# A twelve-stage decoder kernel: inputs loaded in quarters, the context turned in l0_xattn, the output stored per quarter, semaphores set back inside the next norm, and a new split of the ssm products

### What is the reference?

```python
x = x + _L0_attn_ref(_layernorm(x, axis=-1), ...)
x = x + _L0_xattn_ref(32, 64, 256, L0_xattn_w, L0_xattn_u, _layernorm(x, axis=-1), ctx_2048)   # the wkv scan; v is ctx_2048
x = x + _L0_ffn_ref(_layernorm(x, axis=-1), ...)
x = x + _L1_attn_ref(_layernorm(x, axis=-1), ...)
x = x + _L1_xattn_ref(_layernorm(x, axis=-1), ctx_2048, ...)
x = x + _L1_ffn_ref(_layernorm(x, axis=-1), ...)
x = x + _L2_attn_ref(_layernorm(x, axis=-1), ...)      # the ssm scan, below
x = x + _L2_xattn_ref(_layernorm(x, axis=-1), mask_Bx1xSxS_fk0, ctx_2048, ...)
x = x + _L2_ffn_ref(_layernorm(x, axis=-1), ...)
x = x + _L3_attn_ref(_layernorm(x, axis=-1), ...)      # the delta rule
x = x + _L3_xattn_ref(_layernorm(x, axis=-1), ctx_2048, ...)
x = x + _L3_ffn_ref(_layernorm(x, axis=-1), ...)       # 32 experts, 6 of them per token
return x

# in _L2_attn_ref, for each of 512 channels and 16 states:
h = dA_t * h + dBu_t
y = jnp.einsum('bdn,bn->bd', h, C_t)
```

### What does the change do?

x is loaded in four quarters with a semaphore each, and the first norm waits for each quarter as it reaches it. The context is no longer turned in the loading block: its four quarters go to two buffers of l0_xattn that are not in use yet, TensorE turns them at the start of that stage's body, and ScalarE copies them to core_CT after its first copy there. The blocks that cleared semaphores are gone: a stage's semaphores go on a list that SyncE clears at the start of the next norm's block. The norm's own seven semaphores live for the whole kernel and count on. In the last stage each quarter of x is stored once it is added; one block at the end clears what is left. In the ssm stage 80 of the 256 products are pooled, where 96 were (12 of 16 in the first half of a quarter and 8 of 16 in the second, where both had 12), and the jobs D2 and D3 of the first quarter move from ahead of the units to the places that O has in later quarters.

```diff
@@ -55,8 +55,8 @@
 class Scope:
-    def __init__(self, nc, ctx, tag):
-        self.nc, self.ctx, self.tag = nc, ctx, tag
+    def __init__(self, nc, g, ctx, tag):
+        self.nc, self.g, self.ctx, self.tag = nc, g, ctx, tag
     def sb(self, name, shape, dt=F32):
         return self.ctx.enter_context(self.nc.sbuf_tensor(f"{self.tag}_{name}", shape, dt))
...
@@ -66,88 +66,54 @@
     def sem(self, *names):
         s = [self.ctx.enter_context(self.nc.semaphore(f"{self.tag}_{n}")) for n in names]
-        self.ctx.callback(self.zero, s)
+        self.ctx.callback(self.retire, s)
         return s[0] if len(s) == 1 else s
-    def zero(self, sems):
-        with self.nc.Block() as block:
-            @block.sync
-            def _(sp):
-                for sem in sems:
-                    sp.sem_clear(sem)
+    def retire(self, sems):
+        self.g.used = self.g.used + sems
 class Core:
     pass
-def load_resident(nc, g, x, ctx2048, ident):
+def load_resident(nc, g, x, ident):
+    xv = x.rearrange("(t b) s d -> (b s) t d", b=BPT)
+    with nc.Block() as block:
+        @block.sync
+        def _(sp):
+            sp.dma_start(g.ident[:, :], ident).then_inc(g.x_loaded[0], 16)
+            for i in range(NCH):
+                sp.dma_start(g.X[:, i * TPC:(i + 1) * TPC, :], xv[:, i * TPC:(i + 1) * TPC, :]).then_inc(g.x_loaded[i], 16)
+        @block.gpsimd
+        def _(pool):
+            pool.memset(g.ones[:, :], 1.0)
+            pool.memset(g.eps[:, :], LN_EPS)
+def layer_norm(nc, g, tag, step=1, turned=True, early=None):
+    awaited, g.awaited = g.awaited, None
     with ExitStack() as ctx:
-        s = Scope(nc, ctx, "load")
-        cx = s.sb("cx", [P, TPC, D])
-        pt = [s.ps(f"pt{c}", [P, CH]) for c in range(DC)]
-        x_loaded, cx_loaded, cx_free, t_ready, t_free = s.sem("x_loaded", "cx_loaded", "cx_free", "t_ready", "t_free")
-        xv = x.rearrange("(t b) s d -> (b s) t d", b=BPT)
-        cv = ctx2048.rearrange("(t b) s d -> (b s) t d", b=BPT)
-        with nc.Block() as block:
-            @block.sync
-            def _(sp):
-                sp.dma_start(g.ident[:, :], ident).then_inc(x_loaded, 16)
-                sp.dma_start(g.X[:, :, :], xv).then_inc(x_loaded, 16)
-                sp.sem_inc(cx_free, 1)
-                with nc.sync.Fori(0, NCH) as i:
-                    sp.wait_ge(cx_free, 1)
-                    sp.sem_inc(cx_free, -1)
-                    sp.dma_start(cx[:, :, :], cv[:, bass.ds(i * TPC, TPC), :]).then_inc(cx_loaded, 16)
-            @block.tensor
-            def _(pe):
-                pe.wait_ge(x_loaded, 32)
-                pe.sem_inc(t_free, 1)
-                with nc.tensor.Fori(0, NCH) as i:
-                    pe.wait_ge(cx_loaded, 16)
-                    pe.sem_inc(cx_loaded, -16)
-                    pe.wait_ge(t_free, 1)
-                    pe.sem_inc(t_free, -1)
-                    for c in range(DC):
-                        for j in range(TPC):
-                            mm = pe.transpose(pt[c][:, j * P:(j + 1) * P], cx[:, j, c * P:(c + 1) * P], g.ident[:, :])
-                    mm.then_inc(t_ready, 1)
-            @block.scalar
-            def _(act):
-                with nc.scalar.Fori(0, NCH) as i:
-                    act.wait_ge(t_ready, 1)
-                    act.sem_inc(t_ready, -1)
-                    act.sem_inc(cx_free, 1)
-                    act.activation(g.CT[:, 0, bass.ds(i * CH, CH)], pt[0][:, :], ACT.Copy)
-                    act.activation(g.CT[:, 1, bass.ds(i * CH, CH)], pt[1][:, :], ACT.Copy).then_inc(t_free, 1)
-            @block.gpsimd
-            def _(pool):
-                pool.memset(g.ones[:, :], 1.0)
-                pool.memset(g.eps[:, :], LN_EPS)
-def layer_norm(nc, g, tag, step=1, turned=True, early=None):
-    with ExitStack() as ctx:
-        s = Scope(nc, ctx, f"ln{tag}")
+        s = Scope(nc, g, ctx, f"ln{tag}")
+        n0, n1 = g.norms * NCH, g.turns * NCH
+        g.norms, g.turns = g.norms + 1, g.turns + (1 if turned else 0)
+        used, g.used = g.used, []
         st = s.sb("st", [P, NT, 6])
         mv = s.sb("mv", [P, NT, 2])
         rs = s.sb("rs", [P, NT])
         nm = s.sb("nm", [P, NT])
         pt = s.ps("pt", [P, NCH, DC, CH])
-        stats_ready, rstd_ready, nm_ready, xd_ready, xa_ready, t0_ready, t1_ready = s.sem(
-            "stats_ready", "rstd_ready", "nm_ready", "xd_ready", "xa_ready", "t0_ready", "t1_ready")
+        stats_ready, rstd_ready, nm_ready, xd_ready, xa_ready, t0_ready, t1_ready = g.norm_sems
         with nc.Block() as block:
             @block.sync
             def _(sp):
+                for sem in used:
+                    sp.sem_clear(sem)
                 if early is not None:
                     early(sp)
...
@@ -155,6 +121,8 @@
             def _(dve):
                 def stats(i):
+                    if awaited is not None:
+                        dve.wait_ge(awaited[i], 32 if i == 0 else 16)
                     for t in range(i * TPC, (i + 1) * TPC):
                         dve.bn_stats(st[:, t, :], g.X[:, t, :])
                     dve.drain()
...
@@ -164,14 +132,14 @@
                 def normal(i):
                     tiles, t = slice(i * TPC, (i + 1) * TPC), i * TPC
-                    dve.wait_ge(rstd_ready, i + 1)
+                    dve.wait_ge(rstd_ready, n0 + i + 1)
                     dve.scalar_tensor_tensor(nm[:, tiles], mv[:, tiles, 0], -1.0, rs[:, tiles], ALU.mult, ALU.mult).then_inc(nm_ready, 1)
                     dve.tensor_scalar(g.XN[:, t, :], g.X[:, t, :], mv[:, t, 0:1], rs[:, t:t + 1],
                                       ALU.subtract, ALU.mult).then_inc(xd_ready, 1)
                 def copy(i):
                     if turned:
-                        dve.wait_ge(t1_ready, i + 1)
+                        dve.wait_ge(t1_ready, n1 + i + 1)
                         dve.tensor_copy(g.XT[:, 1, i * CH:(i + 1) * CH], pt[:, i, 1, :])
                 stats(0)
...
@@ -741,23 +709,30 @@
 def l0_xattn(nc, g, a):
     with ExitStack() as ctx:
-        s = Scope(nc, ctx, "wkv")
+        s = Scope(nc, g, ctx, "wkv")
         wu = s.sb("wu", [P, 2, DC])
+        tv, qb = s.sb("tv", [P, TOK]), s.sb("qb", [P, TOK + 1])
         loaded = s.sem("loaded")
+        cx_loaded = [s.sem(f"cx{i}_loaded") for i in range(NCH)]
+        cxv = a["ctx_2048"].rearrange("(t b) s d -> (b s) t d", b=BPT)
+        cx = [t.rearrange("p (n d) -> p n d", d=D) for t in (tv[:, 0:TOK // 2], tv[:, TOK // 2:TOK], qb[:, 1:TOK // 2 + 1],
+                                                              qb[:, TOK // 2 + 1:TOK + 1])]
         def early(sp):
             sp.dma_start(wu[:, :, :], a["wkv_wu"]).then_inc(loaded, 16)
+            for i in range(NCH):
+                sp.dma_start(cx[i], cxv[:, i * TPC:(i + 1) * TPC, :]).then_inc(cx_loaded[i], 16)
         layer_norm(nc, g, "0x", early=early)
         xn = g.XN[:, :, :].rearrange("p a b -> p (a b)").rearrange("p (n t) -> p n t", t=TOK)
         om, op, no, a2, e2 = [[s.sb(f"{n}{c}", [P, TOK]) for c in range(DC)] for n in ("om", "op", "no", "a2", "e2")]
         e1 = [xn[:, c, :] for c in range(DC)]
-        ws, tv = s.sb("ws", [P, TOK]), s.sb("tv", [P, TOK])
-        pb, qb = s.sb("pb", [P, TOK + 1]), s.sb("qb", [P, TOK + 1])
+        ws = s.sb("ws", [P, TOK])
+        pb = s.sb("pb", [P, TOK + 1])
         pt = s.ps("pt", [P, DC, NCH, CH])
-        (max_ready, prev_ready, decay_ready, own_ready, prior_ready, exp_ready, exp1_ready, den_ready, rcp_ready, yT_ready,
+        (ct_ready, ct_done, max_ready, prev_ready, decay_ready, own_ready, prior_ready, exp_ready, exp1_ready, den_ready, rcp_ready, yT_ready,
          t_ready) = s.sem(
-            "max_ready", "prev_ready", "decay_ready", "own_ready", "prior_ready", "exp_ready", "exp1_ready", "den_ready",
+            "ct_ready", "ct_done", "max_ready", "prev_ready", "decay_ready", "own_ready", "prior_ready", "exp_ready", "exp1_ready", "den_ready",
             "rcp_ready", "yT_ready", "t_ready")
         by_batch = lambda t: t[:, 0:TOK].rearrange("p (b t) -> p b t", t=S)
         with nc.Block() as block:
...
@@ -791,6 +766,8 @@
                 def sums(c):
                     v = g.CT[:, c, :]
                     dve.wait_ge(exp_ready, c + 1)
+                    if c == 0:
+                        dve.wait_ge(ct_done, 1)
                     dve.tensor_tensor(tv[:, :], e2[c][:, :], v, ALU.mult)
                     dve.tensor_tensor_scan(qb[:, 1:TOK + 1], a2[c][:, :], e2[c][:, :], 0.0, ALU.mult, ALU.add)
                     dve.drain()
...
@@ -849,7 +826,15 @@
                     act.drain()
                     act.activation(om[c][:, :], om[c][:, :], ACT.Exp, scale=-1.0).then_inc(rcp_ready, 1)
+                def context():
+                    for k in range(NCH * DC):
+                        i, c = k // DC, k % DC
+                        act.wait_ge(ct_ready, k + 1)
```

(89 more changed lines are left out.)

### What did one profiled run look like?

The page is one execution under the profiler, slowest core; times in us unless marked ns, Lnnn a source line. Parts: engine busy times, 40 slices in busy tenths (PEclk is TensorE's granted clock), DMA queues, the critical chain, the costliest instruction groups (busy, mean ns, idle before and its releaser), DMA issues. The chain is left out here.

```text
span 5045.6 us, 146638 instructions
## 1 busy us (share of the span) xinstructions
PE 4220.6 (84%) x62162; PEld 2741.5 (54%) x62170; DVE 3221.9 (64%) x5995; ACT 2132.3 (42%) x3776; POOL 1429.9 (28%) x1561
## 2 busy tenths in 40 slices
PE   5706776677776886997999999999999999779998
PEld 4604654323324664444676767676666767445554
DVE  4797653778887776844677767777777777531111
ACT  3436442644443554323554545454454555321110
POOL 0100100088894220000333333333333333112222
PEclk9958897888888998998999999999999999889999
DMA  1000000033331000000000000000000000031111
GB/s 48 1 25 10 1 12 19 29 108 120 121 132 62 1 0 26 26 0 20 10 12 12 12 12 12 12 12 12 14 12 12 12 12 3 8 115 50 48 50 47
DMA packets 66826, 157.66 MB, mean 31 GB/s; under 512 B 12562, under 2 KB 25877, under 8 KB 65685
## 3 DMA queue, kind: packets, MB, share of 16 engines
q1 hardware_dynamic: 66228, 148.92, 8.8%
HBM read 146.26 MB, written 2.62 MB: 30 GB/s over the span
## 5 line engine op out<-in xcount | busy, mean ns | idle before, releaser
L2385 POOL TENSOR_TENSOR dn_eb<-dn_ee,dn_cc 128x512 f32<-128x512 f32 x64 | 66.7, 1042 | 1263.8 <-DVE dn_cc L2499 1263.8
L2917 DVE TENSOR_TENSOR moe_hh<-moe_si,moe_pu 128x512 f32<-128x512 f32 x104 | 71.4, 688 | 450.1 <-PE moe_pu L2806 443.9
L1673 POOL TENSOR_TENSOR ssm_ub<-ssm_dtu,ssm_bcn 128x512 f32<-128x512 f32 x256 | 319.0, 1270 | 27.3 <-DVE ssm_ph L1732 24.7
L2103 PE MATMUL dn_bA<-core_XT,dn_w 128*128 128x512 f32 x512 | 267.6, 647 | 50.4 <-issue 45.6
L2429 DVE SCALAR_TENSOR_TENSOR core_XN<-dn_bA,dn_w,core_XN 128x504 f32<-128x504 f32 (+2 forms) x384 | 280.7, 731 | 28.8 <-ACT core_XN L2276 9.5
L1634 ACT ACTIVATE ssm_da<-core_XN,ssm_al 128x504 f32<-128x504 f32 x256 | 174.0, 683 | 264.9 <-DVE ssm_ph L1732 145.3
L2850 ACT ACTIVATE moe_si<-moe_pg 128x512 f32<-128x512 f32 x104 | 62.1, 597 | 467.4 <-PE moe_pg L2806 467.4
L2869 POOL TENSOR_TENSOR moe_hw<-moe_hh,moe_cb 128x512 f32<-128x512 f32 x100 | 126.7, 1267 | 452.5 <-DVE moe_hh L2917 391.8
L2235 PE MATMUL dn_po<-dn_wo,dn_cT 128*128 128x256 f32 x1024 | 242.1, 390 | 1.1 <-ACT dn_cT L2336 1.1
L1571 PE MATMUL ssm_py<-ssm_hc,core_ident 128*128 128x512 f32 x320 | 192.5, 706 | 57.0 <-DVE ssm_hc L1736 32.1
L1732 DVE TENSOR_TENSOR_SCAN ssm_ph<-ssm_da,ssm_ub 128x512 f32<-128x512 f32 x160 | 195.0, 1219 | 54.6 <-ACT ssm_da L1634 22.0
(11 more groups left out here) (510 smaller groups left out, 10518.0 us busy)
## 6 DMA issues: line engine op xcount, KB each, us to landing
ssm_bcn<-ssm_bct SPq DMA_DIRECT2D x128, 512.0 KB, 3.6
dn_w<-in_dn_w SPq DMA_DIRECT2D x16, 776.0 KB, 4.4
moe_cb<-moe_rows SPq DMA_DIRECT2D x64, 192.0 KB, 2.8
moe_w<-in_moe_w SPq DMA_DIRECT2D x26, 384.0 KB, 11.2
moe_cb<-moe_rows SPq DMA_DIRECT2D x64, 128.0 KB, 2.9
dn_wo<-in_dn_w SPq DMA_DIRECT2D x16, 256.0 KB, 2.7
moe_cb<-moe_rows SPq DMA_DIRECT2D x64, 64.0 KB, 2.6
core_X<-in_x SPq DMA_DIRECT2D x1, 2048.0 KB, 8.8
```

What stands on the lines that cost most here:

```text
L1673: pool.tensor_tensor(ub[u % NUB][:, :], dtu[q % 2][:, c, :], bcn[i % NB][:, 0, :], ALU.mult).then_inc(ub_ready, 1)
L2103: mm = pe.matmul(bank[:, :], wp[:, kc, gi * P:(gi + 1) * P], g.XT[:, kc, q * CH:(q + 1) * CH], start=kc == 0, stop=kc == DC - 1)
```

### How fast was the old version?

| what | value |
|---|---|
| time, median of 3 (lowest to highest) | 5059.61 us (5054.47 to 5064.09) |
| the profiled execution: its time, its span | 5047.37 us, 5045.6 us |
| granted TensorE clock, mean | 0.927 of full speed |
| PE busy | 4220.6 us (84%) |
| DVE busy | 3221.9 us (64%) |
| ACT busy | 2132.3 us (42%) |
| POOL busy | 1429.9 us (28%) |
| core_X<-in_x, 2048 KB, one issue | 8.8 us from issue to landing |
| 1162 to 1300 us (ssm stage): DVE, POOL busy | 111.72 us, 118.30 us of 138 |
| 1300 to 1440 us (ssm stage): DVE, POOL busy | 113.70 us, 120.11 us of 140 |

### Faster or slower?

New time over old: 0.9828, so faster.

The changed kernel takes 4971.65 us (median of 4 runs, 4966.65 to 4976.76); the kernel before took 5058.28 us in the same comparison. The ratio is 0.9828, with a 95% interval of 0.9811 to 0.9845: 87 us off, at an interval of some 78 to 96. The forecast was 4984 (4966 to 5002), 75.6 us under the time given for before, in the right direction and inside its range.

What follows compares the result with a forecast made beforehand. The prediction took four separate places, each ending on its own last wait, as additive: 31 - 1 + 13 + 18 + 16 = 77 us off 5059.6 gives 4983. It predicted 4984 us, range 4966 to 5002.

Steps and rivals of the forecast that it cites:

- The start: Before the first norm: it waits only for the first quarter of x and the identity, 31 us off.
- The context's turning: In l0_xattn: eight 0.6 us copies on ScalarE, idle there while VectorE makes the decay; 1 us at most comes back.
- The end: From the last add to the span's end: 20.9 us becomes about 8, 13 us off.
- The single final block: At the kernel's end, after the last store: one barrier and some 60 clears, 3 us.
- The boundaries: Between stages: some 46 blocks outside the end, at 0.37 us and a few clears each, give 18 us.
- The ssm stage: In the ssm stage: 12 us from fewer GpSimd products and 4 us from two moved D jobs, 16 us off.
- Moving two jobs out of the prologue: In the ssm stage: two D jobs taken out of the prologue give 4 us.
- The new split: In second halves of ssm quarters, bound by GpSimd: four fewer products each, about 4 us per half for three, 12 us.
- The opposite risk: Across TensorE's 4220 busy us: removed idle paid back as two hundredths of clock costs 85 us, time 5068; slower 0.01.

### Why was the prediction right, and where its steps were off?

The forecast was a sum of four gaps that end on their own last wait, and the main cause of the 87 us is what it named: idle time around the work, not work. (A stage's length is counted here from the first instruction of its norm to its last add.) With x loaded whole and the context turned ahead of the first norm again, with the clearing blocks put back, and with the rest of the change left in, the kernel took 5043.0 us against 4971.65: 71.3 us of the gain are those two. The remaining 16.5 us (from 5059.5, the kernel before in that comparison, to 5043.0, at an interval of some 9 to 19) are the ssm stage and the stores.

**The start, 31 us: the gap was right.** The first norm starts at 5.48 us instead of 36.28, 30.8 us less, when its first quarter of x has landed. The context's turning was expected to cost at most 1 us where it went. l0_xattn takes 109.3 us for 109.2, although the step from norm to body became 0.6 quicker: it cost 0.7. The sum had no term for the stages behind the gap. The first one, l0_attn, took 198.7 us in the changed kernel and 195.2 and 196.7 in two profiles of the kernel before, though 196.1 and 197.0 in two kernels that differ from the changed one only later.

**The end, 13 us: right as a sum.** 20.9 us became 7.3, 13.6 off. The stores per quarter brought 4.9 of it: with the old blocks in place, from the last add to the end passed 16.0 us. The clears brought the other 8.7. The single final block was put at 3 us for a barrier and some 60 clears; its 59 clears took 3.7 us, most of them 0.055 us each. A quarter of the bytes still waits 2.5 us after its issue, where all of them waited 7.1, so about 1 us of the wait did not shrink with the size (an estimate, by a straight line through the two). The Trainium skill says in "DMA: Bandwidth & Descriptors", in the section "Anatomy of one DMA — SWDGE (gpsimd) path", that most of a transfer's fixed cost is waiting for the receipt of its last byte. That is said of transfers issued by GpSimd; these are SyncE's, and no run here separates the receipt.

**The boundaries, 18 us: mis-sized, 32 measured.** This is the step that failed by most. VectorE's idle time at the eleven boundaries, from a stage's last add to the next norm, fell from 29.2 to 4.2 us, 25.0 off, and the step from norm to body fell from 0.89 to 0.26 us in eleven stages, another 7. The forecast counted the blocks rightly, 46 outside the end, and priced each at the 0.37 us seen at the end, where nearly all blocks have one clear. It left "a few clears each" almost without a price. One of the 46 stood ahead of the first norm; the other 45 had 359 clears, at 0.055 us each 20 us. With the other 0.27 us of each block, 12 us, that is 31.9, and 32.1 were measured. By these prices a block of 20 semaphores costs four of one. That the clears cost nothing where they went shows where there are most of them: ahead of l3_xattn SyncE first clears 53 semaphores, so its loads start 3.0 us later than they did, and the stage's first matmul still comes 11.7 us after the norm's start, where it came after 12.3.

**The ssm stage, 16 us: mis-sized, 7.4 measured.** It went from 612.2 to 604.2 us, 0.6 of it the step from the norm. Two terms failed. Moving two jobs out of the prologue was to give 4 us and gave nothing. With them back ahead of the units the stage took 604.4 us: the move brings the first scan 5.2 us forward and makes the scans 5.1 us longer. The first 32 units take 75.3 us with the jobs among them and 70.8 without: a job put among the units costs its time there. GpSimd's part of the two jobs is 4.7 us, and it was idle 18 of those 71 us. The new split was to give 12 us and gives 7.5 us of the scans (545.6 with the old split, 538.1 with the new), 6.6 of the stage. The reason was right in part: GpSimd is busy 95 to 96% of a second half with either split, but of the 16.8 us that its busy time fell over all the scans less than half came back as time, where the forecast counted on 4 us of every 5. What holds the rest was not settled. Neither term shows in the time of the whole kernel: with one of them undone, a single run each took 4973.7 and 4974.3 us, inside the spread of the changed kernel (4966.65 to 4976.76).

**The opposite risk, that removed idle time is paid back in TensorE's clock: real in stages, near nothing in sum.** Without the clearing blocks l3_xattn takes 75.9 us instead of 68.5, since TensorE runs 17 us of it at 1.2 GHz that it ran at 2.4. With the early start and no clearing blocks, l1_xattn takes 182 us, and 173.3 to 179.3 in the others, though two profiles of the kernel before alone are 4.3 us apart there. Against that, l3_attn takes 2016 us instead of 2030 to 2034, which was not forecast. The gaps removed between the kernel with both parts undone and the changed one are 71.6 us wide and the time fell by 71.3, so the shifts nearly cancel here. They do not when one part is taken alone: the clearing blocks were worth 29 us with the new start (5000.8 to 4971.65) and 50 with the old (5043.0 to 4992.8), and the start 21 us without the clearing blocks (4992.8 to 4971.65) and 42 with them (5043.0 to 5000.8). Of these 21 us between alone and together, 16 lie in l3_attn: 2033.3 us with both undone, 2019.3 and 2013.9 with one undone, 2016.1 in the changed kernel, each in one profile.

By gaps and stages the terms measure 30.8 - 0.7 + 13.6 + 32.1 + 7.4 = 83.2 us. The medians give 87, with an interval that holds it. The forecast, 77, was nearer than its steps: the boundaries stood 14 too low and the ssm stage 9 too high, and that these two errors had opposite signs is luck.

Why the low stretches of the clock fall where they do was not settled. That l3_xattn is longer by one of them is shown by the granted clock in that stretch, 0.51 where it was 1.00. In l3_attn the busy time of TensorE moves only part of the way (1934.8 us with both parts undone, 1925.3 in the changed kernel, 9.5 of 17 us), so the clock as the only cause there is an inference.

### What carries over to other kernels?

A block whose only work is to clear semaphores costs a barrier of all engines each time (0.33 us here with one clear in it, and 0.055 us more with each further one); make one list and let an idle engine clear it behind the next stage's work, and price such blocks by blocks and by clears. Where stages depend on the clock's state, measure a change of the idle time in the combination in which it will be used: undone one at a time, two parts here showed 50 us of the 71 that they are worth together. A job moved into a loop of engines that wait for each other is not hidden just because one of them has idle time.

### What did the hardware show that was not expected?

- A clear of one semaphore took SyncE 0.055 us, and a block with a single one took all engines 0.33 us, both read from the traces of the changed kernel and the kernel before at their ends.
- The same stage with the same instructions, l3_xattn, took 68.5 to 68.8 us in the four profiles with the clearing blocks and 75.9 in the four without. TensorE's idle time ahead of its first matmul was 17.9 us in the kernel before and 13.3 in the changed one: the shorter one went with the slower stage.
- The granted clock can stay at 0.50 for 17 us while TensorE is never idle, as in the changed kernel's l3_xattn.
- The granted clock over the whole kernel, 0.927 and 0.929, shows none of this; only the stretch does (1.00 and 0.51).
